# The attention weights of a fused layer stored slice by slice in DRAM

**Trace summary.** How to read it: one execution, slowest core, us unless ns; L and a number is a source line. 1 busy time by engine, 2 the same in 40 slices (tenths; PEclk the granted TensorE clock), 3 DMA queues, 4 the chain that set the end, 5 groups by cost and what they waited for, 6 DMA issues and landing times.

```text
span 3404.0 us, 52839 instructions; the slowest of 8 cores (3380.6 to 3404.0 us)
## 1 busy us (share of the span) xinstructions
PE 3183.3 (94%) x16692; PEld 1538.4 (45%) x17024; DVE 2274.0 (67%) x3355; ACT 931.1 (27%) x1654; POOL 595.3 (17%) x499
## 2 busy tenths in 40 slices
PE   3889989999969999999999998999999999999986
PEld 1345555555534444444444444444444444444432
DVE  4678767666536765676666676788657766766765
ACT  2477667576501111110110110122111101101111
POOL 0222203121100000003002103523100120021034
PEclk9899999999989999999999999999999999999998
DMA  9899999987892235226325526678442372264287
GB/s 224 144 161 156 165 173 118 145 116 109 124 171 89 88 127 189 88 90 254 118 87 186 186 87 173 233 239 265 166 173 87 109 262 87 87 210 161 87 222 223
DMA packets 298331, 525.94 MB, mean 155 GB/s; under 512 B 83920, under 2 KB 231504, under 8 KB 255440
## 3 DMA queue, kind: packets, MB, share of 16 engines
q0 software_dynamic: 177552, 285.26, 37.0%
q1 hardware_dynamic: 120512, 237.27, 24.6%
HBM read 386.21 MB, written 100.66 MB: 143 GB/s over the span
## 4 chain that ended last, share of the span: by engine, by line
PE 82%; DMA 5%; SPq 4%; issue 4%; DVE 3%; ACT 2%; POOL 0%; DVEq 0%; POOLq 0%; ACTq 0%
PE bk L484 64%; PE pj L398 13%; DMA acc<-acc_scr 2%; PE pv L450 2%; PE ptp L434 2%; SPq L1214 2%; DMA x<-x 1%; SPq L1167 1%; PE scw L418 1%; DMA lnwb<-lnw 1%; DVE sc L671 0%; PE scw L419 0%; ACT p L1006 0%; DVE x L636 0%; ACT xn L973 0%
## 5 line engine op out<-in xcount | busy, mean ns | idle before, releaser
L484 PE MATMUL bk<-xb,wqd 128*128 128x512 bf16 x3009 | 699.5, 379 | 3.3
L1067 ACT ACTIVATE dh<-bk 128x512 f32<-128x512 f32 x192 | 114.5, 596 | 1386.8 <-PE bk L484 1386.7
L484 PE MATMUL bk<-xb,wp 128*128 128x512 bf16 x2006 | 479.5, 379 | 2.2
L484 PE MATMUL bk<-xb,wr 128*128 128x512 bf16 x2007 | 461.7, 379 | 3.1 <-DVE dh L801 0.9
L484 PEld LDWEIGHTS bk<-xb,wqd 128*128 128x128 bf16 x3072 | 300.6, 98 | 362.4
L484 PE MATMUL bk<-fb,wqd 128*128 128x512 bf16 x1506 | 360.5, 387 | 45.8 <-DVE acc L796 44.3
L398 PE MATMUL pj<-xn2T,wring 128*128 128x512 bf16 x1306 | 312.9, 381 | 4.2 <-DVE t L648 2.1
L484 PEld LDWEIGHTS bk<-xb,wr 128*128 128x128 bf16 x2048 | 200.3, 98 | 242.8 <-issue 1.4
L484 PEld LDWEIGHTS bk<-xb,wp 128*128 128x128 bf16 x2048 | 200.4, 98 | 241.6
L1380 POOL DMA_DIRECT2D wr<-wgu x128 | 68.7, 537 | 1292.4 <-PE bk L484 1278.2
L671 DVE TENSOR_REDUCE sc<-scw 128x1 f32<-128x640 f32 x256 | 209.1, 817 | 107.5 <-PE scw L426 97.0
(11 more groups left out here) (96 smaller groups left out, 3653.7 us busy)
## 6 DMA issues: line engine op xcount, KB each, us to landing
wr<-wgu POOLq DMA_DIRECT2D x128, 1024.0 KB, 5.0
wr<-wd POOLq DMA_DIRECT2D x64, 1024.0 KB, 5.2
acc_scr<-acc SPq DMA_DIRECT2D x56, 1024.0 KB, 5.0
acc<-acc_scr SPq DMA_DIRECT2D x56, 1024.0 KB, 7.3
wring<-wq POOLq DMA_DIRECT2D x32, 1024.0 KB, 14.9
wring<-wo POOLq DMA_DIRECT2D x32, 1024.0 KB, 13.0
x<-x SPq DMA_DIRECT2D x16, 1024.0 KB, 11.4
s_scr<-srow SPq DMA_DIRECT2D x64, 256.0 KB, 7.4
```

The source lines that it names most:

```text
L484: ins = pe.matmul(ps[:], left[:, k, :], right(u, blk, k), start=(start and k == 0), stop=(k == 7), skip_group_check=True)
L1067: s.activation(dh[u % 3][:, 0, :], x_bank(u)[:], AF.Copy, bias=0.0, scale=1.0).then_inc(x1_done, 1)
```

**Timings so far.**

| | us |
|---|---|
| time, median of 3 runs | 3409.97 (3401.3 to 3430.78) |
| profiled execution | 3405.53 |
| its span, slowest core (core 4) | 3404.0 |
| other cores | 3380.6 to 3398.7 |
| TensorE busy (matmul) | 3183.3 (94%) |
| VectorE busy | 2274.0 (67%) |
| ScalarE busy | 931.1 (27%) |
| GpSimd busy | 595.3 (17%) |
| mean granted TensorE clock, core 4 | 0.979 |
| DMA share, windows of 100 us from 200 to 1000 us | 0.79 to 1.23 |
| DMA share, 1050 to 1200 us | 0.24 to 0.25 |
| GpSimd's issue of a `wq` slice, median of 32 | 1.204 |
| GpSimd's issue of a `wv` slice, median of 8 | 0.552 |

**Reference program.**

```python
xn = _layernorm(x)                                    # x: (1, 16384, 2048) f32
# attention: 16 heads, 4 kv heads, HD = 128, window 512
h = xn * rsqrt(mean(xn * xn) + 1e-6) * ln_w
q, k, v = h @ wq, h @ wk, h @ wv                      # wq (2048, 2048), wk, wv (2048, 512)
q, k = rotate(q), rotate(k)
s = (softmax(band(q @ k.T / sqrt(HD))) @ v) @ wo      # wo (2048, 2048)
# feed-forward: int8 weights, 2048 -> 8192 -> 2048
g = silu(((silu(xn @ w_gate * s_gate)) * (xn @ w_up * s_up)) @ w_down * s_down)
out = x + s * g
```

**Patch.** The four arrays of attention weights are rearranged on the host. `wq`, `wk` and `wo` become 256-column slices of 128 partitions, each partition one run of 16 x 256 f32; `wv` becomes two slices of 8 x 512 numbers a partition. The data that arrive in `wring`, their order there, the buffers, the waits and the order of issue are as before. In DRAM before, a partition of a `wq`, `wk` or `wo` slice was 16 runs of 256 numbers (1 KB), and one of a `wv` slice was a run of 4096 numbers inside a row of 8192.

```diff
-    wq_in = dt("wq", [128, 16, D], F32, kind="ExternalInput").ap()
-    wk_in = dt("wk", [128, 16, 512], F32, kind="ExternalInput").ap()
-    wv_in = dt("wv", [128, 16, 512], F32, kind="ExternalInput").ap()
-    wo_in = dt("wo", [128, 16, D], F32, kind="ExternalInput").ap()
+    wq_in = dt("wq", [8, 128, 4096], F32, kind="ExternalInput").ap()
+    wk_in = dt("wk", [2, 128, 4096], F32, kind="ExternalInput").ap()
+    wv_in = dt("wv", [2, 128, 4096], F32, kind="ExternalInput").ap()
+    wo_in = dt("wo", [8, 128, 4096], F32, kind="ExternalInput").ap()
...
         def load_slice(n):
             kind, g, j = SLICES[n]
-            out = wring[n % 4][:]
-            if kind == "V":
-                src = wv_in[:, 8 * j:8 * (j + 1), :]
-                out = out.rearrange("p (k n) -> p k n", n=512)
-            else:
-                src = {"K": wk_in, "Q": wq_in, "O": wo_in}[kind][:, :, 256 * j:256 * (j + 1)]
-                out = out.rearrange("p (k n) -> p k n", n=256)
+            src = {"V": wv_in, "K": wk_in, "Q": wq_in, "O": wo_in}[kind][j]
             if n >= 4:
                 gp.wait_ge(tile_done, LAST_USER[n - 4] + 1)
-            gp.dma_start(out=out, in_=src).then_inc(slice_landed[n % 4], 16)
+            gp.dma_start(out=wring[n % 4][:], in_=src).then_inc(slice_landed[n % 4], 16)
...
-    wq_st = np.ascontiguousarray(wq.reshape(16, 128, D).transpose(1, 0, 2))
-    wk_st = np.ascontiguousarray(wk.reshape(16, 128, 512).transpose(1, 0, 2))
-    wv_st = np.ascontiguousarray(wv.reshape(16, 128, 512).transpose(1, 0, 2))
-    wo_st = np.ascontiguousarray(wo.reshape(16, 128, D).transpose(1, 0, 2))
+    def column_slices(w):
+        return np.ascontiguousarray(
+            w.reshape(16, 128, -1, 256).transpose(2, 1, 0, 3)).reshape(-1, 128, 4096)
+
+    wq_st = column_slices(wq)
+    wk_st = column_slices(wk)
+    wo_st = column_slices(wo)
+    wv_st = np.ascontiguousarray(
+        wv.reshape(2, 8, 128, 512).transpose(0, 2, 1, 3)).reshape(2, 128, 4096)
```

**Estimate beforehand.** TensorE, busy 94% of the span, was taken to bound the kernel. Gains of 4 us in the opening, 5 at the attention stage's end and 3 between made 12: 3410 - 12 = 3398 us, range 3372 to 3418.

**Outcome.** The edit cost 2.8% of the run time.

| | before | changed |
|---|---|---|
| median of all executions, first measurement | 3420.38 us (3401.3 to 3435.03) | 3751.72 us (3505.53 to 3881.05) |
| median of all executions, second measurement | 3405.45 us (3395.54 to 3667.49) | 3499.29 us (3463.38 to 3849.1) |
| ratio, first measurement | | 1.0281, 95% interval 1.0168 to 1.0393 |
| ratio, second measurement | | 1.0204, 95% interval 1.0145 to 1.0263 |

In four of the six executions of the changed kernel that the first measurement recorded, one die or both ran at a lower granted clock and the ratios leave such executions out; the other two took 3505.53 and 3524.93 us. The change makes the kernel about 2% slower.

What follows compares the result with a forecast made beforehand.

Steps and rivals of the forecast that it cites:

- the weights are hardly waited for: In the attention stage, it claimed that no listed TensorE wait ends on a weight slice landing.
- 47 were forecast: In the attention stage, 47 us less GpSimd time issuing 72 weight slices, none of it on the path.
- the 1 us that was forecast: Weight slices in quiet stretches would land about 1 us sooner, judged from V slices; crowded ones perhaps more.
- relief for neighbours: In the attention stage, cheaper weight slices would ease crowded DMA engines for other transfers: 4, 5 and 3 us, 12 in all.
- 5 us back at the end of the stage: At the end of attention, 5 us gained of TensorE's 24.4 us wait for evictions of the last output projection.
- 3 between: Between the opening and the end of the attention stage, 3 us gained from shorter stalls.
- The 4 us of the opening: At the start of attention, 4 us gained, a tenth of TensorE's 48.4 us wait there for transposed activations.
- The rival: Long weight packets delay x loads and transposes in attention: 3434 us, a small chance; slower by over 1% had 0.06.
- three stretches: The starved parts of the attention stage, each losing 8 us in the slower case, giving 3434 us.
- The argument that made it small: V slices already load beside x loads in the opening, so a slowdown from long packets was called a small chance.
- a model of what all slices would become: V slices, already one run per partition, landed in 11.4 us against 11.9 for wq from 460 to 880 us.

**Why the prediction was wrong.**

The prediction was 3398 us, 12 us faster than before, with a range of 3372 to 3418; the kernel became about 2% slower (ratio 1.0204, 95% interval 1.0145 to 1.0263, and 1.0281 in a first measurement).

**The main cause.** A run of 4096 numbers makes one DMA packet that writes 8192 B and takes 624 ns, where a run of 256 numbers wrote 512 B in 60 ns. Where weight packets and a DMA transpose alternate, the packet records show one 256 B packet of the transpose (31 ns) after each weight packet, once in 632 ns, and other packets of the same transpose wait as well (626 to 646 ns for 256 B, some about 1250). The longest transpose into `xn2T` rose from 26.0 us to 61.7 us, mean of the cores. It was the length of the packet and not the new place in DRAM: with the slices contiguous but packets of 512 B the ratio was 0.9985 (0.9955 to 1.0015), with 2048 B 1.0073, with 4096 B 1.0133. And it was the transpose: with the 8192 B packets kept and the twenty transposes made plain copies of the same 256 B pieces, the longest landed after 18.4 us in the mean, and two executions took 3391.7 and 3405.38 us, against a median of 3408.45 before. That is too few for an interval, but it does not stand alone: no 256 B packet of the copies took over 600 ns, where 790 to 1893 by core did in the changed kernel, and the transposes left in place at the end of the stage still landed up to 53.1 us after their issue.

**Right in the main: the weights are hardly waited for, and their loading gets cheaper.** GpSimd's issue fell from 1204 to 591 ns for a wq slice, its busy time by 45 us (595.3 to 550.0; 47 were forecast). The queue of the weights fell from 37.0% to 31.1% of the engines. Slices of wq landed in 9.7 us where they had taken 11.9 from 460 to 880 us, more than the 1 us that was forecast. None of it shows in the time, since TensorE had not waited for slices: before, its longest wait for one was 2.3 us on any core. With the long packets such waits came up: 30.7 us for one `wo` slice on core 2, 5.3 and 4.4 us on two other cores.

**Wrong: "relief for neighbours".** This is the step that failed, in its sign. It took crowding to be a matter of the engines' busy share, and the transposes as a load like any other. The share did fall. The time that a transpose loses beside a weight load grew with how long one weight packet takes, and that rose tenfold, from 60 to 624 ns. The forecast gave 5 us back at the end of the stage and 3 between; on core 4 TensorE's wait for evictions, behind SyncE's transposes for the next stage, rose instead from 24.4 to 56.2 us, and two waits behind late x loads came up in the middle, of 37.3 and 35.7 us. The 4 us of the opening did not come either: its wait went from 48.4 to 48.9 us.

**The rival was named and mis-sized.** The prediction's way to the other side, "long packets of weights take a larger turn at each DMA engine", was held at 8 us for each of three stretches, 3434 us in all, and called a small chance (0.06 for slower by over 1%). Its first half is the measured mechanism; that a transpose held on some engines is held on the others too was not in it. Single waits of TensorE on core 4 were 25 to 54 us long. What was at hand would have priced it better: the packet records of before have 256 B for a transpose's packet, 2048 for one transpose, which is 128 on each engine if they are spread evenly, and the V slices' packets of 8192 B already took about 624 ns there. At a turn of 632 ns, 128 turns would be 81 us, as long as weight packets last there (an estimate); the longest measured landing was 83.6 us. The product is no bound: by it 2048 B packets (173 ns) would give 23 us with the same 8 ns between packets, and the longest landing there was 52.1 us, when the V slices were still of 8192 B packets.

**The argument that made it small did not hold.** V slices, already 8192 B packets, were taken as a model of what all slices would become. They are eight of eighty loads, and their own landing says nothing of what a neighbour pays. The opening, where the argument looked, did stay as it was: four slices are loaded there, all of long packets now, and TensorE's wait is 48.9 us against 48.4. The new waits came later; the first on core 4 ended at 327 us. That several long slices are queued when a transpose comes in the middle of the stage is the likely difference, but no run tried it.

**How it reaches TensorE.** In the kernel before, SyncE's issue of a transpose into `xn2T` took at most 14.5 us on core 4; in the changed one it took 45.0. The x loads and s stores are issued behind transposes or share their queue. An x load took 42.5 us to land, the normalisation of that block waited up to 42.0 us for it, and TensorE waited 37.3 us behind ScalarE's softmax step. In the stretch from 286 to 331 us TensorE was busy for 7.19 of 45 us and its granted clock stood at 0.58, near the lower of its two levels. At 94 GB/s the DMA share still read 1.09: packets of the x load that take 0.32 us in the median took 11.3 to 12.0 us, so engines counted as busy while they were held.

Left open: why weight packets keep alternating with a transpose for tens of us in some transposes and not in others, and what in the transposes couples the engines. That the coupling comes with the transpose is shown by the plain copies; its cause inside the chip was not tried. The transposes at the end of the stage were left in place in all runs, so their share of the loss is read from their landings and the waits alone.

**What to carry to other kernels.**

Longer runs in DRAM made this load cheaper and the DMA transposes beside it dearer: before packets are lengthened, look for DMA transposes under way beside them. The number of their packets on an engine times the time of the new packet gives a first size (81 us here against 83.6 measured at 8192 B), but it fell short at 2048 B. A DMA share near 1 with few GB/s can be engines that are held and not bandwidth that is used up; the waits say whether it costs anything. Where a load is not waited for, its speed is worth nothing, and the price to its neighbours is all that is left of the change.

**What the runs showed of the hardware.**

- A packet of the weights, cast from f32 to bf16 on the way, took 60 ns for 512 B written, 173 for 2048 B, 324 for 4096 B and 624 for 8192 B. Per byte that is 0.117 ns at 512 B and 0.076 at 8192 B, so most of the saving is there at 2048 B (0.084).
- Beside 8192 B packets a DMA transpose landed up to 83.6 us after its issue, and its issue held SyncE up to 53.7 us; a plain copy in the same 256 B pieces landed within 23.8 us and its issue took 0.6 us in the median. Beside 512 B packets the longest landing of such a transpose was 40.4 us on one core and 17.9 to 30.7 us on the others. The Trainium skill ("DMA: Bandwidth & Descriptors", section "Rules for kernel authors") says that a transpose next to ordinary DMAs needs nothing. That stands among rules on keeping the data whole; of the time these runs show otherwise: the kernel took 2% longer with 8192 B packets beside its transposes.
